# A flag made on one partition, contexts in front of a transpose, and masks on GpSimd

**Profile.** How to read it: one execution, slowest core, us unless ns; L and a number is a source line. 1 busy time by engine, 2 the same in 40 slices (tenths; PEclk the granted TensorE clock), 3 DMA queues, 4 the chain that set the end, 5 groups by cost and what they waited for, 6 DMA issues and landing times.

```text
span 133.1 us, 2415 instructions; the slowest of 8 cores (123.9 to 133.1 us)
## 1 busy us (share of the span) xinstructions
PE 113.5 (85%) x897; PEld 61.8 (46%) x897; DVE 97.9 (74%) x179; ACT 85.8 (64%) x111; POOL 21.5 (16%) x47
## 2 busy tenths in 40 slices
PE   6999996999999999779999902999996996899800
PEld 6656672223222232534564501364442796599800
DVE  5268498998999998898897802526986277999950
ACT  2557879999999999979977308828980510400330
POOL 7063592000000000012005000000002002070440
PEclk9999999999999999999999975569999999999995
DMA  1699789999990000000000000000000000000032
GB/s 49 163 315 332 268 163 178 330 278 200 167 185 3 5 0 0 0 5 0 0 5 0 0 0 0 5 0 0 0 0 0 5 0 2 0 7 0 5 94 79
DMA packets 6533, 9.46 MB, mean 71 GB/s; under 512 B 1010, under 2 KB 3700, under 8 KB 6516
## 3 DMA queue, kind: packets, MB, share of 16 engines
q1 hardware_dynamic: 6098, 9.18, 27.7%
q10 hardware_dynamic: 418, 0.07, 0.3%
HBM read 7.67 MB, written 1.57 MB: 69 GB/s over the span
## 4 chain that ended last, share of the span: by engine, by line
PE 59%; DVE 14%; ACT 8%; issue 8%; another core or an unknown queue 4%; POOL 3%; DVEq 1%; ACTq 0%; POOLq 0%
PE acc L614 19%; PE slot L583 14%; PE slot L591 6%; ACT weights L797 6%; DVE atts L1092 5%; PE slot L505 4%; PE acc L700 3%; PE slot L517 2%; DVE stats L1048 2%; DVE weights L1018 2%; PE slot L662 2%; PE acc L558 1%; DVE x L1215 1%; POOL rstd L978 1%
## 5 line engine op out<-in xcount | busy, mean ns | idle before, releaser
L797 ACT ACTIVATE weights<-slot,shift 128x1024 f32<-128x1024 f32 x64 | 66.4, 1166 | 4.2 <-PE slot L583 2.3
L1018 DVE SCALAR_TENSOR_TENSOR weights<-raw,weights 128x1024 f32<-128x1024 int32 x44 | 52.4, 1229 | 12.1 <-ACT weights L797 12.1
L614 PE MATMUL acc<-weights,vst 128*17 128x256 f32 (+1 forms) x384 | 34.0, 464 | 0.0
L583 PE MATMUL slot<-stack 64*128 64x256 f32 (+1 forms) x192 | 27.2, 369 | 8.0 <-ACT weights L797 6.7
L583 PEld LDWEIGHTS slot<-stack 64*128 64x128 f32 x192 | 14.5, 187 | 30.3 <-ACT weights L797 20.4
L679 PE MATMUL slot<-hst,atts 128*128 128x129 f32 x128 | 15.9, 276 | 1.1 <-DVE atts L1092 1.1
L679 PEld LDWEIGHTS slot<-hst,atts 128*128 128x128 f32 x128 | 15.1, 192 | 1.5 <-DVE atts L1092 1.3
L614 PEld LDWEIGHTS acc<-weights,vst 128*17 128x17 f32 x384 | 8.5, 98 | 14.5 <-issue 7.9
L591 PE MATMUL slot<-nonedge,minus 128*128 128x512 bf16 x40 | 12.5, 396 | 0.0
L1092 DVE SCALAR_TENSOR_TENSOR atts<-query_exp,key_floor,edges 128x256 f32<-128x256 f32 (+2 forms) x20 | 11.9, 654 | 0.0
L931 POOL TENSOR_TENSOR rstd<-vareps,minus_half 128x2 f32<-128x2 f32 (+1 forms) x3 | 3.3, 1109 | 46.5 <-DVE vareps L1055 46.5
(11 more groups left out here) (159 smaller groups left out, 112.1 us busy)
## 6 DMA issues: line engine op xcount, KB each, us to landing
raw<-in_adjT SPq DMA_DIRECT2D x8, 512.0 KB, 8.2
stack<-k_scratch SPq DMA_DIRECT2D x8, 128.0 KB, 4.5
stack<-q_scratch SPq DMA_DIRECT2D x8, 128.0 KB, 6.3
xT_sb<-in_xT SPq DMA_DIRECT2D x2, 256.0 KB, 4.5
k_scratch<-k_halves SPq DMA_DIRECT2D x1, 512.0 KB, 5.4
q_scratch<-q_halves SPq DMA_DIRECT2D x1, 512.0 KB, 7.2
x_sb<-in_x SPq DMA_DIRECT2D x1, 512.0 KB, 9.0
out<-ctxn SPq DMA_DIRECT2D x2, 192.0 KB, 2.4
```

The source lines that it names most:

```text
L583: mm = pe.matmul(ps[:, at:at + w], stack[rows, 1, pair, t * 128:(t + 1) * 128], stack[rows, 0, pair, cols_of[c]], start=(j == 0), stop=(j ...
L614: mm = pe.matmul(acc[VW * i:VW * i + HD + 1, acc_cols(c, g)], vst[:, t, g * HG + i], weights[:, u % BUFFERS, at:at + w], start=(t == 0 and ...
L797: act.activation(weights[:, u % BUFFERS], place(("unit", u))[:], ACT.Exp, bias=shift[:], scale=SCALE).then_inc(exp_done, 1)
L1018: dve.scalar_tensor_tensor(out=to, in0=raw[:, t, cols_of[c]].unsqueeze(1).to_broadcast([128, per, w]), scalar=0.0, in1=to, op0=ALU.is_gt, ...
```

**Timings so far.**

| what | value |
|---|---|
| median of 3 runs | 134.93 us (134.34 to 135.49) |
| the profiled execution's own time | 134.86 us |
| its span on the slowest core (7) | 133.1 us |
| TensorE matmul busy | 113.5 us, 85% |
| VectorE busy | 97.9 us, 74% |
| ScalarE busy | 85.8 us, 64% |
| GpSimd busy | 21.5 us, 16% |
| TensorE clock granted on core 7, 75 to 85 us | 0.68 |
| flag store issued, flag load issued on core 7 | 65.10 us, 76.05 us |

**Reference program.**

```python
x = layernorm(x + attention(x, adj, Wq, Wk, Wv, Wo, bo))   # 8 heads of 16, softmax over keys with adj > 0
h = x @ W.T
e = leaky_relu((h @ a1)[:, None] + (h @ a2)[None, :], 0.2)
x = layernorm(x + softmax(where(adj > 0, e, -9e15)) @ h)    # x: 8 x 1024 x 128, adj: 8 x 1024 x 1024
```

**Modification.** The flag is compared on partition 0 alone, straight into `needed`, without the store and the load. The last contexts run before the x1T transpose of chunk 1; that step, `h` and `fi` of chunk 1 move into the tail, and the PSUM places change with them. GpSimd multiplies the mask into 11 of the 64 units; VectorE goes from 44 to 40 and TensorE from 20 to 13. The edge conversions stand earlier.

```diff
-MASKED_BY = "sssm" * 12 + "ssmm" * 4
+MASKED_BY = "sssm" * 4 + "ssgm" * 4 + "sssg" * 4 + "ssgm" * 3 + "ssmm"
 PE_AT = {
-    57: [("ctx", 1)], 61: [("ctxT", 1)], 63: [("wo", 1)], 65: [("x1T", 1)], 67: [("h", 1), ("fi", 1)],
+    57: [("ctx", 1)], 61: [("ctxT", 1)], 63: [("wo", 1)],
 ACT_AT = {
-    61: [("ctxT", 1)], 63: [("x1T", 1)],
+    61: [("ctxT", 1)],
 DVE_AT = {
-    18: [("nonedge7", 0)], 22: [("edges7", 0)], 29: [("edges1", 0)], 33: [("edges3", 0)],
-    37: [("div", 0), ("unorm", 0)], 43: [("too_far", 0)], 46: [("y", 0), ("stats", 0)], 48: [("norm", 0)], 51: [("edges0", 0)], 55: [("h", 0)],
-    56: [("edges2", 0)], 57: [("div", 1)], 58: [("att0", 0)], 59: [("att1", 0)], 60: [("needed", 0)], 61: [("att2", 0)], 62: [("y", 1), ("stats", 1)],
-    63: [("norm", 1), ("att3", 0)],
-    64: [("h", 1), ("edges4", 0)], 67: [("att0", 1), ("att1", 1), ("att2", 1), ("att3", 1), ("att4", 1), ("att5", 1), ("edges6", 0)],
+    18: [("nonedge7", 0)], 22: [("edges7", 0)], 29: [("edges1", 0)], 32: [("edges3", 0)], 34: [("edges0", 0)],
+    37: [("div", 0), ("unorm", 0)], 43: [("too_far", 0)], 46: [("y", 0), ("stats", 0)], 48: [("norm", 0)], 51: [("edges2", 0)],
+    54: [("edges4", 0)], 55: [("h", 0)], 57: [("div", 1)], 58: [("att0", 0)], 59: [("att1", 0)], 61: [("att2", 0)],
+    62: [("y", 1), ("stats", 1), ("att3", 0), ("norm", 1)],
+    64: [("edges6", 0)], 65: [("h", 1)], 66: [("att0", 1)], 67: [("att1", 1), ("att2", 1), ("att3", 1), ("att4", 1), ("att5", 1)],
...
-RING_JOBS = (("ctx", 0), ("h", 0), ("fi", 1))
+RING_JOBS = (("ctx", 0), ("h", 0))
...
-            sp.wait_ge(too_far_made, 1)
-            sp.dma_start(flag_scratch.rearrange("o h -> h o"), too_far[:]).then_inc(flags_out, 16)
-            sp.wait_ge(flags_out, 16)
-            sp.dma_start(too_far_row[:], flag_scratch).then_inc(flags_in, 16)
...
             wait_free(("job", ("tail", 0)))
+            job("x1T", LAST - 1)
             job("ctx", LAST)
...
             wait_free(("job", ("tail", 2)))
-            for name in ("wo", "x1T", "h", "fi"):
+            fill(FILL["wo"])
+            job("wo", LAST)
+            job("h", LAST - 1)
+            job("fi", LAST - 1)
+            for name in ("x1T", "h", "fi"):
                 fill(FILL[name])
                 job(name, LAST)
...
             for g in range(NG):
                 read_acc(LAST, g)
+            job("x1T", LAST - 1)
+            job("ctxT", LAST)
             for name in ("h", "fi"):
                 job(name, LAST - 1)
-            job("ctxT", LAST)
...
-                dve.tensor_scalar(too_far[:], margin[:], 0.0, None, ALU.is_lt).then_inc(too_far_made, 1)
-
-            def need_exact():
-
-                dve.wait_ge(flags_in, 16)
-                dve.tensor_reduce(needed[:], too_far_row[:], AX_X, ALU.max).then_inc(needed_made, 1)
+                dve.tensor_scalar(needed[:], margin[0:1, :], 0.0, None, ALU.is_lt).then_inc(needed_made, 1)
```

More of the change, by code:

```diff
@@ L144, in __init__ @@
         self.contexts_to = {key: i + 1 for i, key in enumerate(contexts)}
-        beside = [step for step in self.steps if step[0] == "job" and step[1][0] not in ("stack", "values", "vsum")
+        late = [("job", ("x1T", len(CHUNKS) - 2)), ("job", ("h", len(CHUNKS) - 2))]
+        beside = [step for step in self.steps + late if step[0] == "job" and step[1][0] not in ("stack", "values", "vsum")
                   and step[1] not in RING_JOBS]
@@ L255, in build_fast @@
         margin = sb("margin", [128, 1], F32)
-        too_far = sb("too_far", [128, 1], I32)
-        too_far_row = sb("too_far_row", [1, 128], I32)
         x_sb = sb("x_sb", [128, T, D], F32)
@@ L296, in build_fast @@
         part_scratch = [nc.dram_tensor(f"{n}_scratch", [128, 2, HALF], F32, kind="Internal").ap() for n in "qk"]
-        flag_scratch = nc.dram_tensor("flag_scratch", [1, 128], I32, kind="Internal").ap()
         JOBS = ["q", "k", "stack", "cc", "v", "vsum", "unorm", "ctx", "ctxT", "wo", "x1T", "h", "fi", "out"]
@@ L353, in build_fast @@
         y_made = [sem(f"y{n}_made") for n in range(len(OUT_GROUPS))]
-        too_far_made = sem("too_far_made")
-        flags_out = sem("flags_out")
-        flags_in = sem("flags_in")
         dve_step = sem("dve_step")
@@ L411, in step_place @@
         def step_place(name, c):
+            if (name, c) == ("fi", LAST - 1):
+                return tail[2][:, 0:HALF]
             if c < LAST:
@@ L621, in job @@
                     return
-                if c < LAST:
+                if c < LAST and (name, c) != ("fi", LAST - 1):
                     wait_free(("job", (name, c)))
@@ L652, in job @@
                     pe.wait_ge(x1_made, c + 1)
+                    if c == LAST:
+                        pe.wait_ge(taken["fi"], c)
                     for i, t in enumerate(tiles):
@@ L1137, in folded_lengths @@
                 dve.tensor_reduce(unorm[:], step_place("unorm", 0)[:, 0:2], AX_X, ALU.add).then_inc(taken["unorm"], 1)
-            HEAD_STEPS = {"stack": take_stack,  "vbias": lambda _: value_bias(), "unorm": lambda _: folded_lengths(), "needed": lambda _: need_exact()}
+            HEAD_STEPS = {"stack": take_stack,  "vbias": lambda _: value_bias(), "unorm": lambda _: folded_lengths()}
             atts_begun = [0]
```

**Outcome.** The kernel now needs 6.2% more time.

The change makes the kernel slower: 143.0 us median (142.72 to 144.51, 4 runs) against 134.9 us, a ratio of 1.062 (95% interval 1.053 to 1.071). In some executions the cores of one die run some per cent longer at a lower clock; times are compared without these, which leaves 2 of the 7 runs of the kernel before in the experiments.

What follows compares the result with a forecast made beforehand. Bounds: the slowest core's ScalarE stall, blamed on the flag transfers, and work left on the path. 134.9 - 9.2 (flag) - 1.0 (contexts) - 0.6 (conversion) - 1.0 (TensorE masks) + 1.0 (slower masks) = 124.1 us; predicted 124.5, range 121.5 to 131.5.

Steps and rivals of the forecast that it cites:

- The masks on GpSimd in 11 units, 1 us given back for slower masks: Eleven GpSimd masks: their length hidden by the contexts' lag; 1 us added for slower masks when both engines touch SBUF.
- 2.1 us forecast: GpSimd's mask of one unit: estimated at 2.1 us, from 1.04 us for 512 columns.
- the lag that hides it: Contexts lag by two to three pairs of units, claimed to hide GpSimd's 2.1 us for a unit.
- The strongest way to the other side, 137 us: ScalarE's stall stays and eleven GpSimd masks of over 4 us hold up contexts and VectorE: 137 us.
- ScalarE's stop: Core 7's ScalarE stands still for 5.93 us from 74.53 us, held to come from the two flag transfers.
- The flag, 9.2 us: Without the two flag transfers ScalarE's stall and TensorE's lower clock go: 9.2 us off the slowest core.
- every core should then run like core 0: Without the transfers all cores run like core 0 (123.9 us against core 7's 133.1): 9.2 us off the slowest.
- ScalarE waits behind those 4-byte packets: At the stall, ScalarE, probably its instruction stream, waits behind the flag transfers' packets; 5.93 us on core 7.
- The tail, 1.0 + 0.6 us: Last contexts fill TensorE's wait for the layer norm, 1.0 us; an edge conversion leaves the last stretch, 0.6 us.
- Seven units without a TensorE mask, 1.0 us: At most 5.5 us less TensorE work; only 1 us counted, as ScalarE's exponentials are as full in the first chunk.

**Why the prediction was wrong.**

The main cause of the slower kernel is that GpSimd's mask multiplies and VectorE's work exclude each other. With the old mask split in the otherwise changed kernel the time was 128.6 us; with GpSimd in 11 units it is 143.0 us. Cores start differently, so both are also counted from an early step of ScalarE, its copy of the values into `vst`, to the end: 104.2 us with the old split and 118.6 us with GpSimd (medians of the eight cores; on the slowest cores 127.6 - 22.95 = 104.6 us and 141.0 - 22.34 = 118.7 us). So the GpSimd masks cost 14 us. Eleven multiplies on a tile nobody reads, beside the old split, cost 18.4 us. And where GpSimd spent as long in the chain with fills that read nothing, the kernel took 132.5 us. VectorE's busy time rises by 10.3 us (97.9 to 108.2) with four masks fewer. The longest mask takes 3.16 us instead of 1.22 us, and it is not the masks alone: the edge conversions go from 5.5 to 7.4 us, the normalisations from 2.3 to 5.9 us.

The Trainium skill's page "SBUF — State Buffer", in its section "Who interferes with whom", has VectorE's second port pair shared with GpSimd under an exclusive lock, taken by a VectorE instruction with two inputs in SBUF only against a GpSimd instruction that reads SBUF. By that rule the masks (two SBUF inputs) collide with the multiplies and not with the fills; the traces agree: the longest mask takes 3161 ns beside the multiplies and 1444 ns beside the fills.

Point by point:

- **The masks on GpSimd in 11 units, 1 us given back for slower masks.** This step failed most. The length was read well, 2.1 us forecast and 2112 to 2177 ns measured for six of the eleven (3475 ns at most), and so was the lag that hides it. What was wrong is the step from there to a price: the lag hides the wait for the result, not VectorE's lost time. With the old split VectorE was busy 51.5 of the 60 us from 40 to 100 us, where ten of the eleven multiplies begin, so 11 x 2.1 = 23 us of GpSimd work that excludes VectorE's had no room. In place of the 1 us stand 14 us. The strongest way to the other side, 137 us, was named with ScalarE's stop still there and GpSimd masks of over 4 us; the stop was gone, no GpSimd mask took 4 us, and the collision alone was larger.
- **The flag, 9.2 us.** That the two transfers cause ScalarE's stop was right; the size was not. With the flag alone changed the kernel took 130.7 us, 3.1 us less than the 133.8 us beside it (4.2 us less than the 134.9 us of the first measurement), and the stop was gone from all eight cores. For core 7 alone 9.2 us was a fair reading: its copy into `vst` began at 18.33 us and that of core 0 at 18.41 us, so they differ by the stop and what follows from it. What failed is that every core should then run like core 0. In the kernel before, that copy began between 18.33 and 22.69 us, and the late cores had the shorter stops: core 2 began it at 22.69 us, stopped for 2.9 us and ended at 132.8 us. Without its stop such a core is the slowest: with the flag alone changed, 127.4 us with that copy at 21.58 us, against 123.2 us with it at 17.89 us. And the step "ScalarE waits behind those 4-byte packets" does not fit the trace: on core 7 the store's packets are over at 66.2 us, and the stop begins at 74.5 us.
- **The tail, 1.0 + 0.6 us.** Right in size. From that copy to the end the kernel with the flag alone changed took 105.8 us in the median of its cores, and the kernel with the contexts and edge conversions moved as well 104.2 us: 1.6 us less. The two moves were not separated.
- **Seven units without a TensorE mask, 1.0 us.** Not measured by itself. TensorE had less mask work but waited: in the stretches 45 to 55, 65 to 75 and 85 to 95 us it was busy 17.5 of 30 us, where the kernel with the old split has 29.8 us. The first table is the changed kernel's (core 7), the second that kernel's (core 4); columns are PE, PEld, DVE, ACT and POOL busy, the granted clock, DMA share and GB/s.

```profile
45.00:55.00 10.00, 7.05 (x46) 1.56 (x46) 10.00 (x7) 6.57 (x7) 5.18 (x2) 0.92 0.01 2
65.00:75.00 10.00, 4.75 (x46) 2.35 (x48) 9.06 (x9) 4.48 (x5) 4.54 (x3) 0.78 0.01 2
85.00:95.00 10.00, 5.70 (x55) 3.22 (x48) 9.02 (x14) 5.48 (x9) 6.11 (x3) 0.80 0.00 0
```

```profile
45.00:55.00 10.00, 9.84 (x79) 2.95 (x76) 10.00 (x10) 9.98 (x12) 0.00 (x0) 1.00 0.01 2
65.00:75.00 10.00, 10.00 (x129) 5.58 (x125) 8.76 (x16) 9.12 (x11) 0.49 (x1) 1.00 0.01 2
85.00:95.00 10.00, 10.00 (x111) 4.81 (x110) 7.71 (x10) 8.82 (x10) 0.00 (x0) 1.00 0.00 0
```

In the first stretch VectorE is full in both, with 7 instructions in ten microseconds instead of 10; in the other two it is busy 9.1 and 9.0 us against 8.8 and 7.7 us. TensorE idles behind it, and its clock, 1.00 in all three stretches with the old split, is granted at 0.78 to 0.92 in the mean, between its two levels of 1.2 and 2.4 GHz. That is part of the 14 us; how much of it was not separated.

A sign was there before the change, in the trace of the kernel before (core 7; GpSimd's three powers, then VectorE's masks at the first two; start us, us):

```profile
59.46 1.42 POOL L961 TENSOR_TENSOR uroot<-unorm,half 128x1 f32<-128x1 f32 x1 [38.74 <-DVE unorm L1137]
71.28 1.93 POOL L931 TENSOR_TENSOR rstd<-vareps,minus_half 128x4 f32<-128x4 f32 x1 [10.40 <-DVE vareps L1055]
101.67 0.70 POOL L931 TENSOR_TENSOR rstd<-vareps,minus_half 128x2 f32<-128x2 f32 x1 [28.45 <-DVE vareps L1055]
```

```profile
59.24 1.22 DVE L1018 SCALAR_TENSOR_TENSOR weights<-raw,weights 128x1024 f32<-128x1024 int32 x1
...
71.11 1.23 DVE L1018 SCALAR_TENSOR_TENSOR weights<-raw,weights 128x1024 f32<-128x1024 int32 x1
```

Two columns took 0.70 us with VectorE idle, four columns 1.93 us and one column 1.42 us beside a mask. The number of columns does not explain that, as one column took twice the time of two. A wait for the mask does: the mask beside the one column ends at 60.46 us and the power 0.42 us later; the mask beside the four ends at 72.34 us and the power 0.87 us later. No run isolates it.

**What to carry to other kernels.**

Before work goes from VectorE to GpSimd, ask whether VectorE is full where it lands, and look for what happens to each of VectorE's instructions that meets a GpSimd instruction reading SBUF. Here the masks, with two tensors in SBUF, were held up, and so were conversions and normalisations with one. Then most of GpSimd's busy time is added instead of overlapping (23 us of multiplies cost 14 and 18 us), and a lag that hides GpSimd's latency is no help. Look at minimum, median and maximum of the instruction on the engine that stayed: an unchanged median beside a maximum of 1.22 + 2 us is the mark of a collision. And when the slowest core is compared with the quickest, count both from a common point behind the first loads, and do so for all cores: what is taken from the slowest core counts only down to the next one, which may be slow for another reason.

**What the hardware showed that was not expected.**

- With the eleven multiplies beside the old mask split, a GpSimd multiply of 2.1 us stood some 10 us (12.02 us in the record) while VectorE's instructions came without a gap. The engine that waited was not served between two of them.
- The two transfers of the flag, a store in 4-byte pieces and a load of one 512-byte piece, made ScalarE stop for 2.9 to 6.6 us on six cores of eight, though none of ScalarE's instructions there waits for them. The stop stands ahead of the same copy (`ctxT`) on all six. It ends between 80.1 and 81.8 us of each core's own span, though it begins between 74.5 and 78.9 us. On cores 4, 6, 1 and 2 its end is within 0.3 us of the issue of the flag load; on core 7 it comes 4.4 us after that, on core 5 8.1 us. That the transfers cause the stop is shown by taking them out. What in ScalarE waits is open.
- The store was issued at 65.10 us on core 7 and its packets were over at 66.2 us, but the load that waits for the store was issued only at 76.05 us.
- GpSimd fills, which only write, left VectorE's masks alone (1444 ns at most, as without them) but stretched the edge conversions (684 ns to 1311 ns in the median).
